# Zeroing and loads spread out, and the first attention's scores moved behind its products: a two-layer cross-attention with experts on one core

## The chip, the cores and the metric

One NeuronCore of a Trainium2 chip runs the whole program in one launch. The metric is device time in microseconds. The kernel before took 2064.93 us as the median of 3 runs (2061.94 to 2070.76).

## The reference

Two layers over 8 batches of 100 queries with width 256, each layer a cross-attention to 1444 keys of width 128 (16 heads of 128) and a feed-forward:

```python
x = x + L0_xattn(layernorm(x), ctx, mask)   # softmax(q k' / sqrt(128), masked) v, 8 key/value heads
x = x + L0_ffn(layernorm(x))                # ternary-quantised x times quantised weights
x = x + L1_xattn(layernorm(x), ctx)         # q and k RMS-normalised with gains, 16 key/value heads
x = x + L1_ffn(layernorm(x))                # 64 experts, top 6 of a softmax gate, and 2 shared experts

q = (hidden @ Wq).reshape(B, S, H, D)
scores = einsum('bhqd,bkhd->bhqk', q, k) * scale
attn = softmax(scores)
out = einsum('bhqk,bkhd->bqhd', attn, v).reshape(B, S, H * D) @ Wo
```

All of it is float32.

## The kernel before, in words

Everything is float32 computed as three products of halves (hi and lo parts in fp32r), so each value is rounded to hi by ScalarE and the rest, lo, is formed by VectorE. The attention works in the width of the context: Wq Wk' is folded into A (so queries have 128 columns per head) and Wv Wo into B. The stages follow each other: folding of A and B, `queries_phase`, `attention_phase` for layer 0 (74 to 695 us of the profiled execution); a seam that forms layer 1's weights and key norms; `queries_phase` and `attention_phase` for layer 1 (`rms` is true there); then the experts. Each is a block in which five engines run their own in-order queues, tied by semaphores.

**Queries.** TensorE forms the queries head by head: a first half (batches 0 to 3, heads 0 to 15, counted by `st_s`) and a second half. VectorE copies a head's result into `st`, a buffer with two slots of four heads; SP stores a full slot to DRAM (`keep`, L411 to L416), and the fifth to eighth head of the next round wait until the slot's store has landed (`kept`). SP also loads batch 0's context in two layouts, transposed (`load_T`) and natural (`load_N`), and for layer 1 POOL loads the first three tiles of side rows (`load_r`, the key norms) and stores the last key norms (`store_r`).

**Attention.** The 1600 query rows of a batch are 13 tiles of 128 (the last has 64). A *turn* u takes one tile through the engines, in a software pipeline (`step`, L812 to L824):

- TensorE: `scores` of tile u in three thirds of 512, 512 and 420 keys, three matmuls each (L734 to L736), into the banks `S`; `rest`: a third of the context products of a group of tiles (`context_product`, L764 to L769, 12 or 10 matmuls) and the 12 transposes of tile u-2 (`turn`, L750); `projections` of two or three heads (L779).
- VectorE, turn u, in this order: `take_o`, the division of a finished group by its softmax sums (L942), the sum into X, the split of q; `soft`, the maxima of tile u (L890, L896); the split of the natural context in turns 3 to 5 and of the next transposed context and mask in turn 12; then `reciprocals` and the lo parts of tile u-2 (`e_low`, L909 and L912).
- ScalarE: split of q, exponentials of tile u-1 (L1044), then the hi parts of tile u-2 (L1052).

Tiles are grouped in four: a group ends at tile `GROUP_LAST` = 2, 5, 8, 12. Its reciprocals are due in turn LAST+2, its context products in turns LAST+3, +4 and +5, its division in turn LAST+6, its projections in LAST+6 and LAST+7; turns of 13 and more are turns of the next batch. There is one bank `O` for the products, so the first product of a group waits for the division of the group before it:

```python
if j == 0 and (b > 0 or g > 0):
    pe.wait_ge(o_taken, 4 * b + g)
```

SP carries a batch's loads and the divisors' way through DRAM (`spread`: four writes, a wait, a broadcast read). At the end of layer 1 it also loads the shared experts' weights into the context's buffers (`load_shared`), which must wait until the last context is split, and waits for them. In layer 0's attention POOL fills the experts' rows in DRAM with zeros, 56 pieces of 1 MB (`Next.clear`, L1407), eight at the start of each of the first seven batches.

Of the kernel before, what the change touches and what calls it, by code (L numbers as in the profile page):

```python
# [14 lines left out]
NB = 8  # L15
# [5 lines left out]
H = 16  # L21
# [243 lines left out]
SLOTS_B = 3 * TILES_B  # L265
# [96 lines left out]
def queries_phase(k, tag, rms, xnT, A_hi, A_lo, ahead, qd, ctxT_in, ctxN_in, mask_in, r_in, Wq, ident, sc_d,  # L362
# [6 lines left out]
    xhi_s, xlo_s, mm, hi_s, st_s, lo_s, st_late, padded = (  # L369
        sem(n) for n in ("xhi", "xlo", "mm", "hi", "st", "lo", "st_late", "padded"))  # L370
# [8 lines left out]
    with ExitStack() as k.phase:  # L379
# [12 lines left out]
        with nc.Block() as block:  # L392
            @block.gpsimd
            def _(pool):
                pool.memset(ahead.ctxN_raw[:, KB - 1, :], 0.0).then_inc(padded, 1)
                if rms:
                    for tile in range(BUFS):
                        ahead.load_r(pool, r_in, 0, tile)
                    for n in (GROUPS_K - 2, GROUPS_K - 1):
                        store_r(pool, r_in.rearrange("(h b) k -> h (b k)", h=H), rT, n, r_stored)  # L400
                for s in spent:
                    pool.sem_clear(s)

            @block.sync
            def _(sp):
                ahead.load_T(sp, ctxT_in[0])
                if not rms:
                    ahead.load_mask(sp, mask_in[0])
                sp.wait_ge(padded, 1)
                ahead.load_N(sp, ctxN_in[0])  # L410

                def keep(s):
                    half, g = divmod(s, NG)
                    sp.wait_ge(st_late if half else st_s, HG * (g + 1))
                    sp.dma_start(qd[HALF * half:HALF * (half + 1), :, HG * Q * g:HG * Q * (g + 1)].rearrange("b c n -> c b n"),
                                 st[:, s % 2].rearrange("c b h q -> c b (h q)")).then_inc(kept[s % 2], 16)  # L416

                for s in range(NG):
                    keep(s)
                if rms:  # L420
                    sp.wait_ge(sc_taken, 2)
                    sp.dma_start(sc_d.rearrange("b (h q) -> (b h) q", h=H), scT[:]).then_inc(sc_stored, 16)
                    sp.wait_ge(sc_stored, 16)
                    sp.wait_ge(sc_zero, 1)
                    for i in range(full):
                        sp.dma_start(back[NB * i:NB * (i + 1), :], sc_d[:, 128 * i:128 * (i + 1)]).then_inc(sc_moved, 16)
                    sp.dma_start(back[NB * full:n_back, 0:64], sc_d[:, 128 * full:HB]).then_inc(sc_moved, 16)
                for s in range(NG, 2 * NG):
                    keep(s)
                if rms:  # L430
                    sp.wait_ge(sc_moved, 16 * TILES_B)
                    sp.wait_ge(r_stored, 16 * (CH - GK * (GROUPS_K - 2)))
# [153 lines left out]


def attention_phase(k, tag, rms, X, xnT, ident, identR, part, ahead, qd, Bw, sc_rows, ctxT_in, ctxN_in, mask_in, r_in,
                    following, routing, load_shared, spent, rden_d):

# [16 lines left out]
    with ExitStack() as k.phase:  # L609
# [22 lines left out]
        with nc.Block() as block:  # L632
            @block.sync
            def _(sp):
# [26 lines left out]
                for nb in range(1, NB):  # L661
                    b = nb - 1
# [14 lines left out]
                    spread(b, 1)  # L677
                    spread(b, 2)
                spread(NB - 2, 3)
                if load_shared:  # L680
                    sp.wait_ge(ctxT_split, 3 * NB)
                    sp.wait_ge(ctxN_split, 3 * NB)
                    load_shared(sp)
                for g in range(4):
                    spread(NB - 1, g)
                if following:
                    following.wait(sp)
                for i in range(2):
# [8 lines left out]
            @block.gpsimd  # L697
            def _(pool):
                pool.memset(den[:], 1.0).then_inc(zeroed, 1)
                if following:  # L700
                    following.zeros(pool)
                    for b in range(NB - 1):
                        pool.wait_ge(scores_taken, SLOTS_B * b + 1)
                        following.clear(pool, b, NB - 1)
                if routing:
                    routing.constants(pool)
                for s in spent:
                    pool.sem_clear(s)
                if rms:
                    for n in range(BUFS, NB * TILES_B + 10):  # L710
                        if n < NB * TILES_B:
                            pool.wait_ge(scores_taken, 3 * (n - BUFS + 1))
                            ahead.load_r(pool, r_in, n // TILES_B, n % TILES_B)
                        if routing:
                            for rb, copies in routing.steps_at(routing.POOL_AT, n):
                                if rb < NB - 2:
                                    for i in copies:
                                        routing.scatter(pool, rb, i)

            @block.tensor  # L720
            def _(pe):
# [89 lines left out]

                def step(b, lag):  # L812
                    for u in range(TILES_B):
                        for c in range(3):
                            scores(b, 3 * u + c)
                        if b == 0 and u == 0:
                            pe.wait_ge(zeroed, 2)
                        route(TILES_B * b + u)
                        if lag:
                            rest(b - 1, u + TILES_B)  # L820
                        rest(b, u)
                        if lag:
                            projections(b - 1, u + TILES_B)
                        projections(b, u)  # L824
# [283 lines left out]
SHARED = 2  # L1108
# [274 lines left out]
class Next:  # L1383
# [20 lines left out]
    def zeros(self, pool):  # L1404
        pool.memset(self.zero[:], 0.0).then_inc(self.zeroed, 1)

    def clear(self, pool, part, parts):  # L1407

        if part == 0:
            pool.wait_ge(self.zeroed, 1)  # L1410
        for i in range(self.pieces * part // parts, self.pieces * (part + 1) // parts):
            lo, hi = self.WIDTH * i, min(self.WIDTH * (i + 1), self.rows.shape[1])
            pool.dma_start(self.rows[:, lo:hi], self.zero[:, 0:hi - lo]).then_inc(self.cleared, 16)

    def wait(self, sp):
        sp.wait_ge(self.loaded, 64)
# [756 lines left out]
def attention_layer(k, layer, X, xnT, ident, identR, part, a, scratch, following=None, ready=None, experts=None,  # L2173
# [5 lines left out]
    t, kv, rms = f"l{layer}", (H // 2, H)[layer], bool(layer)  # L2179
    qd, sc_d, r_rows, rden_d = scratch  # L2180
    sources = [a[f"{n}{layer}"] for n in ("WqT", "WkT", "WvT", "Wo")]
    with ExitStack() as held:
# [4 lines left out]
        with ExitStack() as made:  # L2187
# [28 lines left out]
            spent.append(k.end_stage())  # L2216
            if first:
                first[0].close()
        routing = load_shared = None
        if experts:  # L2220
            rows_d, results_d, out = experts
            routing = Routing(k, lambda name, shape, dt=F32: hold(held, f"m_{name}", shape, dt), X, ident, a["gateT"], rows_d)
# [6 lines left out]
            def load_shared(sp):  # L2229
                for h in range(SHARED):  # L2230
                    sp.dma_start(sgu[:, h], a["wgu"][ROUTED + h]).then_inc(shared_in, 16)
                    sp.dma_start(sd[0:FC, h], a["wd"][ROUTED + h]).then_inc(shared_in, 16)
                sp.wait_ge(shared_in, 32 * SHARED)
        attention_phase(k, t, rms, X, xnT, ident, identR, part, ahead, qd, Bw, sc_rows, a["ctxT"], a["ctxN"], a["mask"],
                        r_rows, following, routing, load_shared, [s for _, sems in spent for s in sems], rden_d)
        rest.close()
        for stack, _ in spent:
            stack.close()
# [73 lines left out]
```

## Time and profile before

| | |
|---|---|
| median of 3 runs | 2064.93 us |
| profiled execution | 2065.57 us |
| its span | 2063.8 us |
| TensorE busy | 1936.5 us, 94% |
| weight loads on TensorE | 1642.8 us, 80% |
| VectorE busy | 1517.3 us, 74% |
| ScalarE busy | 1283.5 us, 62% |
| GpSimd busy | 509.3 us, 25% |
| DMA | 316.08 MB, mean 153 GB/s |
| first attention | 74 to 695 us |
| second attention | 1088 to 1716 us |

The profile is one execution. PE is TensorE's matmuls, PEld its weight loads, DVE is VectorE, ACT ScalarE, POOL GpSimd, SP the engine that issues most DMAs (SPq is its queue). A line number is one of the kernel before. Start times are microseconds from the start of the span. The end of a matmul is modelled, and matmuls overlap, so the distance between two starts is what one takes of the engine.

### The profile page before, as it was taken

Reading aid. Unit: us, or ns where it says so; the run is one execution under the profiler, and the core shown is the slowest. Engines: PE = TensorE matmul, PEld = TensorE weight load, DVE = VectorE, ACT = ScalarE, POOL = GpSimd, SP = SyncE. Lnnn points to the kernel's source line nnn. Section 1 sums busy time; section 2 is a strip of 40 time slices with the busy share of each in tenths; the row PEclk is TensorE's granted clock in tenths of the full one; section 3 lists DMA queues with packets and bytes.
Section 4 is the critical chain, followed back from the end, with each engine's and each line's share of the span. In section 5 each row is a group of like instructions: output and inputs, shape, how many; then the busy total and the mean of one; then the engine's idle time right before and its main releaser. Section 6 shows DMA issues by size and latency. Waiting matters only on the chain. (4 is left out here: it accounts for less than half of the span.)

```text
span 2063.8 us, 35834 instructions
## 1 busy us (share of the span) xinstructions
PE 1936.5 (94%) x10539; PEld 1642.8 (80%) x10539; DVE 1517.3 (74%) x4525; ACT 1283.5 (62%) x3102; POOL 509.3 (25%) x835
## 2 busy tenths in 40 slices
PE   6699999999999999999898999999999998999992
PEld 6588888888888877888677888888888886777661
DVE  5388878888887698877547888888888865555554
ACT  4377777767766587888447777777777762222220
POOL 0100000000000277776202213223223212233331
PEclk9899999999999999999999999999999999999996
DMA  5716515515510220010408566576566433999994
GB/s 183 299 61 225 190 51 217 202 51 206 209 32 13 90 94 24 24 57 4 139 34 216 159 173 172 156 182 171 157 181 171 130 105 89 264 311 314 306 301 162
DMA packets 142451, 316.08 MB, mean 153 GB/s; under 512 B 22154, under 2 KB 88074, under 8 KB 133450
## 3 DMA queue, kind: packets, MB, share of 16 engines
q1 hardware_dynamic: 107946, 162.73, 26.5%
q0 software_dynamic: 34336, 151.32, 23.3%
q8 instruction: 80, 1.31, 0.3%
q14 instruction: 89, 0.73, 0.1%
HBM read 221.87 MB, written 92.08 MB: 152 GB/s over the span
## 5 line engine op out<-in xcount | busy, mean ns | idle before, releaser
L912 DVE TENSOR_TENSOR l_e_lo<-l_T,l_e_hi 128x512 fp32r<-128x512 f32 (+3 forms) x624 | 368.4, 618 | 192.8 <-ACT l_e_hi L1052 192.7
L1052 ACT ACTIVATE l_e_hi<-l_T 128x512 fp32r<-128x512 f32 (+1 forms) x624 | 317.6, 581 | 308.9 <-PE l_T L750 308.8
L750 PE MATMUL l_T<-ident,l_E 128*128 128x128 f32 (+1 forms) x2496 | 301.4, 270 | 4.1 <-DVE l_e_lo L912 3.8
L1044 ACT ACTIVATE l_E<-l_E,l_negm 128x512 f32<-128x512 f32 (+1 forms) x416 | 298.2, 729 | 10.2 <-DVE l_negm L896 10.1
L750 PEld LDWEIGHTS l_T<-ident,l_E 128*128 128x128 f32 (+1 forms) x2496 | 276.2, 140 | 19.7 <-issue 9.4
L734 PE MATMUL l_S<-l_ctxT_hi,l_q_hi 128*128 128x512 f32 (+3 forms) x624 | 267.9, 429 | 20.4 <-DVE l_mx L890 17.7
L764 PE MATMUL l_O<-l_e_hi,l_ctxN_hi 128*128 128x384 f32 (+1 forms) x704 | 250.5, 356 | 22.9 <-DVE xnT L942 20.1
L766 PE MATMUL l_O<-l_e_hi,l_ctxN_lo 128*128 128x384 f32 (+1 forms) x704 | 242.6, 345 | 0.0
L765 PE MATMUL l_O<-l_e_lo,l_ctxN_hi 128*128 128x384 f32 (+1 forms) x704 | 242.2, 344 | 0.0
L1643 ACT ACTIVATE s_sq<-s_ps 128x512 f32<-128x512 f32 (+1 forms) x364 | 215.7, 599 | 38.8 <-PE s_ps L1551 13.4
L736 PE MATMUL l_S<-l_ctxT_hi,l_q_lo 128*128 128x512 f32 (+3 forms) x624 | 238.0, 381 | 0.0
L735 PE MATMUL l_S<-l_ctxT_lo,l_q_hi 128*128 128x512 f32 (+3 forms) x624 | 237.9, 381 | 0.0
L345 POOL DMA_DIRECT2D l_side<-r_rows x224 | 119.5, 540 | 426.0 <-DVE l_mx L890 416.8
L1715 DVE TENSOR_REDUCE s_ss<-s_sq 128x4 f32<-128x512 f32 (+2 forms) x364 | 185.0, 544 | 45.3 <-POOL s_sq L1525 44.8
L764 PEld LDWEIGHTS l_O<-l_e_hi,l_ctxN_hi 128*128 128x128 f32 x704 | 132.7, 188 | 46.4 <-DVE xnT L942 35.5
L734 PEld LDWEIGHTS l_S<-l_ctxT_hi,l_q_hi 128*128 128x128 f32 (+1 forms) x624 | 115.4, 185 | 48.2 <-DVE l_mx L890 18.4
L890 DVE CUSTOM_DVE_ANT_0 l_E<-l_S,l_side,l_sc_now 128x512 f32<-128x512 f32 (+1 forms) x208 | 150.8, 741 | 2.0 <-issue 1.1
L1549 PE MATMUL s_ps<-s_Wh,s_ch 128*128 128x512 f32 (+1 forms) x364 | 148.1, 407 | 2.3 <-POOL s_cl L1517 1.1
L1926 POOL DMA_INDIRECT result_rows<-ex_y,ex_to x101 | 98.1, 971 | 188.4 <-ACT ex_y L2060 186.5
L1551 PE MATMUL s_ps<-s_Wh,s_cl 128*128 128x512 f32 (+1 forms) x364 | 142.5, 392 | 0.0
L1550 PE MATMUL s_ps<-s_Wl,s_ch 128*128 128x512 f32 (+1 forms) x364 | 142.0, 390 | 0.0
L2115 DVE COPY ex_hidT<-ex_hid_ps 96x256 f32<-96x256 f32 (+1 forms) x117 | 48.2, 412 | 127.4 <-PE ex_hid_ps L1990 127.4
(303 smaller groups left out, 3894.7 us busy)
## 6 DMA issues: line engine op xcount, KB each, us to landing
token_rows<-zero POOLq DMA_DIRECT2D x56, 1024.0 KB, 13.4
ex_wgu<-in_wgu SPq DMA_DIRECT2D x101, 352.0 KB, 5.1
ex_wd<-in_wd SPq DMA_DIRECT2D x101, 192.0 KB, 6.8
l_side<-r_rows POOLq DMA_DIRECT2D x32, 564.1 KB, 4.6
ex_rows<-token_rows SPq DMA_DIRECT2D x101, 128.5 KB, 7.0
l_ctxT_raw<-in_ctxT SPq DMA_DIRECT2D x16, 722.0 KB, 4.6
l_ctxN_raw<-in_ctxN SPq DMA_DIRECT2D x16, 704.0 KB
l_rden_b<-rden_rows SPq DMA_DIRECT2D x48, 192.0 KB, 3.3
```

Source lines behind the costliest of these rows:

```text
L734: pe.matmul(out, qh, ctxT_hi[:, lo:lo + w], start=True, stop=False)
L735: pe.matmul(out, qh, ctxT_lo[:, lo:lo + w], start=False, stop=False)
L736: pe.matmul(out, ql, ctxT_hi[:, lo:lo + w], start=False, stop=True).then_inc(scores_ready, 1)
L750: ins = pe.transpose(T_ps[c][0:w, 128 * j:128 * j + rows], E[0:rows, buffer_of(b, t), lo:lo + w], ident[0:rows, 0:rows])
L764: pe.matmul(out, ctxN_hi[:, j, :], e_hi[:, j, lo:lo + w], start=(j == 0), stop=False)
L765: pe.matmul(out, ctxN_hi[:, j, :], e_lo[:, j, lo:lo + w], start=False, stop=False)
L766: ins = pe.matmul(out, ctxN_lo[:, j, :], e_hi[:, j, lo:lo + w], start=False, stop=False)
L912: dve.tensor_tensor(e_lo[:, TB * c:TB * c + n, at:at + rows], T_ps[c][:, 0:128 * n].rearrange("p (j q) -> p j q", j=n)[:, :, 0:rows], e_hi ...
L1044: act.activation(E[0:rows, buffer_of(b, t), lo:lo + w], said, ACT.Exp, bias=negm[0:rows, t:t + 1], accum_out=den[0:rows, kk, c:c + 1]).the ...
L1052: act.activation(e_hi[:, TB * c:TB * (c + 1), at:at + rows], T_ps[c][:, :].rearrange("p (j q) -> p j q", j=TB)[:, :, 0:rows], ACT.Copy).th ...
L1643: act.activation(sq[0:n, M * (i % 2) + m, :], ps[0:n, m, :], ACT.Square).then_inc(sq_s, 1)
L1715: dve.tensor_reduce(ss[0:n, i, HG * m:HG * (m + 1)], sq[0:n, M * (i % 2) + m, :].rearrange("p (h d) -> p h d", h=HG) [:, :, 0:HD if m < 2 ...
```

## The change

In the queries phase POOL's loads and stores of the second layer wait until the 16 heads of the first half are copied, and SP issues the four stores of the first half ahead of the natural context. In the attention phase SP issues the last batch's first divisors ahead of the shared experts' loads, and waits for those loads only after all divisors. The zeroing is issued in single pieces, each at its own point between the end of batch 0 and batch 6. In the first attention alone, a turn's scores stand behind its `rest`, ahead of its `projections`; the second keeps the order.

```diff
@@ queries_phase, POOL
                 if rms:
+                    pool.wait_ge(st_s, H)
                     for tile in range(BUFS):
                         ahead.load_r(pool, r_in, 0, tile)
@@ queries_phase, SP
-                sp.wait_ge(padded, 1)
-                ahead.load_N(sp, ctxN_in[0])
...
+                ahead.load_T(sp, ctxT_in[0])
+                if not rms:
+                    ahead.load_mask(sp, mask_in[0])
                 for s in range(NG):
                     keep(s)
+                sp.wait_ge(padded, 1)
+                ahead.load_N(sp, ctxN_in[0])
@@ attention_phase, SP
                 spread(NB - 2, 3)
+                spread(NB - 1, 0)
                 if load_shared:
                     sp.wait_ge(ctxT_split, 3 * NB)
                     sp.wait_ge(ctxN_split, 3 * NB)
                     load_shared(sp)
-                for g in range(4):
+                for g in range(1, 4):
                     spread(NB - 1, g)
+                if load_shared:
+                    sp.wait_ge(shared_in, 32 * SHARED)
@@ attention_phase, POOL
-                    for b in range(NB - 1):
-                        pool.wait_ge(scores_taken, SLOTS_B * b + 1)
-                        following.clear(pool, b, NB - 1)
+                    for i in range(following.pieces):
+                        pool.wait_ge(scores_taken, SLOTS_B + 4 * i)
+                        following.clear(pool, i)
@@ attention_phase, TensorE
                 def step(b, lag):
                     for u in range(TILES_B):
-                        for c in range(3):
-                            scores(b, 3 * u + c)
+                        if rms:
+                            for c in range(3):
+                                scores(b, 3 * u + c)
                         if b == 0 and u == 0:
                             pe.wait_ge(zeroed, 2)
                         route(TILES_B * b + u)
                         if lag:
                             rest(b - 1, u + TILES_B)
                         rest(b, u)
+                        if not rms:
+                            for c in range(3):
+                                scores(b, 3 * u + c)
                         if lag:
                             projections(b - 1, u + TILES_B)
                         projections(b, u)
@@ Next
-    def clear(self, pool, part, parts):
-
-        if part == 0:
+    def clear(self, pool, i):
+
+        if i == 0:
             pool.wait_ge(self.zeroed, 1)
-        for i in range(self.pieces * part // parts, self.pieces * (part + 1) // parts):
-            lo, hi = self.WIDTH * i, min(self.WIDTH * (i + 1), self.rows.shape[1])
-            pool.dma_start(self.rows[:, lo:hi], self.zero[:, 0:hi - lo]).then_inc(self.cleared, 16)
+        lo, hi = self.WIDTH * i, min(self.WIDTH * (i + 1), self.rows.shape[1])
+        pool.dma_start(self.rows[:, lo:hi], self.zero[:, 0:hi - lo]).then_inc(self.cleared, 16)
```

`SLOTS_B` is 39, the thirds of a batch; `scores_taken` counts the thirds whose maxima VectorE has formed.

## Rows read from the trace of the kernel before

**Rows 1.** Stages: stretch, length, busy us (instructions) of PE, PEld, DVE, ACT, POOL; PEclk, DMA, GB/s.

```profile
180.00:250.00 70.00, 68.84 (x407) 61.27 (x406) 58.03 (x168) 49.82 (x131) 4.20 (x8) 1.00 0.37 132
```

**Rows 2.** Waits, 110 to 700 us: who waited <- for whom: us, times, longest.

```profile
DVE l_e_lo L912 <- ACT l_e_hi L1052: 98.5, 71, 2.3
...
PEld l_O L764 <- DVE xnT L942: 16.8, 23, 0.8
```

**Rows 3.** Timeline of PE, batch 3, turns 5 and 6: start, us, engine, line, operation.

```profile
336.56 0.35 PE L736 MATMUL l_S<-l_ctxT_hi,l_q_lo 128*128 128x420 f32 x1
337.34 0.45 PE L764 MATMUL l_O<-l_e_hi,l_ctxN_hi 128*128 128x384 f32 x1 [0.42 <-DVE xnT L942]
...
344.12 0.33 PE L764 MATMUL l_O<-l_e_hi,l_ctxN_hi 128*128 128x384 f32 x1
...
346.21 1.47 PE L750 MATMUL l_T<-ident,l_E 128*128 128x128 f32 x12
347.51 1.03 PE L779 MATMUL l_Y<-l_B,xnT 128*100 128x256 f32 x4
348.19 0.58 PE L734 MATMUL l_S<-l_ctxT_hi,l_q_hi 128*128 128x512 f32 x1
```

**Rows 4.** Timeline of DVE, batch 3: turn 4, turn 12, and the half tile.

```profile
332.56 0.59 DVE L890 CUSTOM_DVE_ANT_0 l_raw<-l_S,l_side 128x420 f32<-128x420 f32 x1
...
333.26 0.68 DVE L858 TENSOR_TENSOR l_ctxN_lo<-l_ctxN_raw,l_ctxN_hi 128x512 fp32r<-128x512 f32 x1
333.86 0.15 DVE L923 TENSOR_REDUCE l_rden_now<-l_den 128x3 f32<-128x9 f32 x1
...
334.75 1.29 DVE L912 TENSOR_TENSOR l_e_lo<-l_T,l_e_hi 128x512 fp32r<-128x512 f32 x2
...
336.67 0.61 DVE L942 TENSOR_TENSOR xnT<-l_O,l_rden_b 128x448 f32<-128x448 f32 x1
...
380.90 0.67 DVE L353 TENSOR_TENSOR l_ctxT_lo<-l_ctxT_raw,l_ctxT_hi 128x512 fp32r<-128x512 f32 x1
...
385.13 1.27 DVE L912 TENSOR_TENSOR l_e_lo<-l_T,l_e_hi 128x512 fp32r<-128x512 f32 x2
...
394.70 0.71 DVE L912 TENSOR_TENSOR l_e_lo<-l_T,l_e_hi 128x256 fp32r<-128x256 f32 x2
```

**Rows 5.** Timeline of PE, second attention, batch 7, turns 7 to 9.

```profile
1664.88 0.35 PE L736 MATMUL l_S<-l_ctxT_hi,l_q_lo 128*128 128x420 f32 x1
1668.35 0.69 PE L764 MATMUL l_O<-l_e_hi,l_ctxN_hi 128*128 128x384 f32 x1 [3.12 <-DVE xnT L942]
...
1672.36 2.42 PE L750 MATMUL l_T<-ident,l_E 128*128 128x128 f32 x12
...
1675.29 0.59 PE L734 MATMUL l_S<-l_ctxT_hi,l_q_hi 128*128 128x512 f32 x1
```

**Rows 6.** Single microseconds, columns as in rows 1.

```profile
1667.00:1668.00 1.00, 0.00 (x0) 0.00 (x0) 0.27 (x1) 0.77 (x2) 0.00 (x0) 0.73 0.35 117
...
1674.00:1675.00 1.00, 1.00 (x8) 0.95 (x7) 0.76 (x2) 0.74 (x3) 0.00 (x0) 0.86 0.78 202
...
1012.00:1013.00 1.00, 0.00 (x0) 0.00 (x0) 0.00 (x0) 0.00 (x0) 0.00 (x0) 0.55 0.84 253
...
1100.00:1101.00 1.00, 0.10 (x1) 0.00 (x0) 0.07 (x1) 1.00 (x5) 0.00 (x0) 1.00 0.88 246
```

**Rows 7.** Timeline of POOL, start of the first attention.

```profile
76.64 4.44 POOL L1413 DMA_DIRECT2D token_rows<-zero  x8 [0.67 <-DVE l_mx L890]
```

**Rows 8.** DMA issues, 0 to 130 us: count, KB each, median us to landing.

```profile
l_q_raw<-q_rows SPq DMA_DIRECT2D x3, 192.0 KB, 24.3
```

**Rows 9.** Waits, 80 to 130 us.

```profile
PE l_S L734 <- DVE l_mx L890: 16.0, 1, 16.0
```

**Rows 10.** Waits, 1000 to 1060 us.

```profile
PE l1q_ps L445 <- DVE l1q_st L540: 6.1, 1, 6.1
```

**Rows 11.** Timeline of SP's queue, batch 7 of the second attention.

```profile
1657.19 1.20 SPq L649 DMA_DIRECT2D rden_rows<-l_rden_T  x4
```

More of the change, by code:

```diff
@@ L405, in _ @@
             def _(sp):
-                ahead.load_T(sp, ctxT_in[0])
-                if not rms:
-                    ahead.load_mask(sp, mask_in[0])
-                sp.wait_ge(padded, 1)
-                ahead.load_N(sp, ctxN_in[0])
                 def keep(s):
@@ L588, in attention_phase @@
 def attention_phase(k, tag, rms, X, xnT, ident, identR, part, ahead, qd, Bw, sc_rows, ctxT_in, ctxN_in, mask_in, r_in,
-                    following, routing, load_shared, spent, rden_d):
+                    following, routing, load_shared, shared_in, spent, rden_d):
     nc = k.nc
@@ L2218, in attention_layer @@
                 first[0].close()
-        routing = load_shared = None
+        routing = load_shared = shared_in = None
         if experts:
@@ L2232, in load_shared @@
                     sp.dma_start(sd[0:FC, h], a["wd"][ROUTED + h]).then_inc(shared_in, 16)
-                sp.wait_ge(shared_in, 32 * SHARED)
         attention_phase(k, t, rms, X, xnT, ident, identR, part, ahead, qd, Bw, sc_rows, a["ctxT"], a["ctxN"], a["mask"],
-                        r_rows, following, routing, load_shared, [s for _, sems in spent for s in sems], rden_d)
+                        r_rows, following, routing, load_shared, shared_in, [s for _, sems in spent for s in sems], rden_d)
         rest.close()
```

## The prediction

> **What bounds the kernel now.** I read the table of stages first. In the steady part of the first attention TensorE is busy 68.8 of 70 us and its clock is at the full level [rows 1], so nothing is won there but by taking work or waits off TensorE, and every wait added to TensorE adds to the end. The waits of that stage come next: TensorE waits only for VectorE's division of a finished group (xnT, L942), 23 times for 16.8 us in all, 0.73 us each, while VectorE itself waits 98.5 us for ScalarE's rounded transposes, which costs nothing [rows 2]. The timelines say how the two engines lie to each other. Of a turn's work on TensorE the scores take some 2.1 us, the context products 2.09 us (344.12 to 346.21), the transposes 1.30 us, two heads' projections 0.68 us [rows 3]. VectorE does the same turn in a fixed order: division if one is due, softmax maxima of this turn's scores, splits, reciprocals, then the remainders (L912) of the tile two turns back [rows 4].
>
> **The order in the first attention.** Before, a turn runs scores, products and transposes, projections. What VectorE does behind the last maxima is hidden under the next scores. After, it is products and transposes, scores, projections, so what follows the scores on TensorE is at once the next turn's product or transpose. No instruction is added or removed; what changes is what TensorE stands before while VectorE finishes. I count from the end of a turn's scores, with VectorE idle until they come (it was idle for products plus transposes, 3.4 us, and has nothing else in its queue). The maxima of the last third start 0.1 us later (an estimate; the hand-overs in the rows are 0.05 to 0.15 us). From there, by the starts in [rows 4]: 0.70 us to the next operation, 0.60 us if a third of the natural context is split, 0.89 us if reciprocals are due, 0.66 us a third of remainders and 1.92 us all three, 0.55 us the division (0.61 us for the wide group).
>
> *The division.* The first context product of a group (L764, j=0) waits for the division of the group before it (o_taken). For three of four groups both fall in the same turn number (8, 11, and 18 = 5 of the next batch), 23 times in the stage, which is the 23 of [rows 2]. Before, 2.1 us of scores stand ahead of that wait. After, nothing does: turns 4, 7 and 10 have no projections either, and each has reciprocals. Chain: 0.1 + 0.70 + 0.89 + 1.92 + 0.55 + 0.06 = 4.2 us after the scores' end. An unhindered product starts 0.16 us before the modelled end of the last score matmul (as at 344.12; the product at 337.34 started 0.6 us late by this measure [rows 3]). So TensorE stands 4.4 us; in turn 5, with a split and the wide group, 5.05 us. Sum: 16 x 4.4 + 7 x 5.05 = 106 us, less what the same waits cost before, 15 us.
>
> *Lesser waits, once in each batch but the last or the first (7 times).* Turn 0: VectorE's turn 12 carries the split of the next context and its mask, 4.23 us (380.90 to 385.13 [rows 4]), before the remainders that the transposes of turn 0 need; the last third is ready at 0.1 + 0.70 + 4.23 + 2.0 = 7.0 us, and TensorE, with 0.7 us of projections and 1.8 us of product, would have been there at 3.1: 3.9 us. Turn 1: no product and no projection ahead of the half tile's transposes, whose last third waits until 2.8 us instead of 0.5: 2.35 us. Turn 2: the product needs the first remainders of the half tile, 0.1 + 0.70 + 0.89 + 0.36 us [rows 4] against 0.6: 1.5 us. Turn 4: a split stands ahead of the remainders: 0.8 us. Together 8.55 x 7 = 60 us. The first three turns of batch 0 have no product to cover anything: 5 us more than now. The other turns have a product and usually projections ahead of the transposes and come out even.
>
> *TensorE's clock.* The nearest row is the one idle stretch of this length, at the end of the second attention: TensorE stands 3.12 us, and the following 12 products, 12 transposes and two heads take from 1668.35 to 1675.29, 6.94 us [rows 5], against 2.09 + 1.30 + 0.68 = 4.1 us plus a slow first matmul: 2.7 us more. The granted clock is 0.73 in the microsecond 1667 and 0.86 in 1674 [rows 6]: it fell to its 1.2 GHz level during the idle stretch and rose again in 1674. It also fell within the 6 us idle stretch at 1009 to 1015 (0.55 in the microsecond 1012), and it stayed at 1.00 through an idle of 1.7 us at 1100 [rows 6]. The new waits, 4.4 and 5.05 us, are nearer to the 3.1 and 6 us than to the 1.7. From both sides: 0 if it never falls, 2.7 us a time if as in [rows 5]. I take 2.3 for each of the 23, as a longer wait uses up more of the slow time idle, and 1.2 for the 3.9 us waits, which are broken into pieces: 53 + 8 = 61 us. The order so costs 106 - 15 + 60 + 5 + 61 = 217 us.
>
> On the clock the Trainium skill ("TensorE: Matmul & The Clock Gate", HAM oscillation) describes a loop in which every wait throttles the clock again and the burst behind it starts cold, the extra time being half of the throttled time. The trace agrees in kind: 2.7 us lost over some 5.9 us of work in [rows 5]. By the rule's half the clock's part would be 23 x 2.95 = 68 us instead of 53, an estimate from that page, and the total some 15 us later; it speaks against this change.
>
> **The transfers.** (1) The zeroing of the expert rows. Before, POOL issues 8 pieces of 1 MB at 76.6 us [rows 7]; batch 0's loads of q, issued behind them, take 24.3 us to land [rows 8], and ScalarE's split of q, then VectorE and the scores wait: TensorE stands 16.0 us [rows 9]. After, no piece is issued until batch 0 is over, then one in four thirds. What is left ahead of q is 3.1 MB of weights, context and mask, some 7 us at the rate at which POOL's 8 MB and these 3 MB passed before q landed (24.3 us [rows 8], with what was in flight); q then lands about when it is wanted. Gain 15 us, and 2.3 us for the clock that had fallen. The 56 pieces end at third 259 of 312, before the stage ends, and a piece of 2.5 us delays a later small load by no more than itself, which has turns to spare; cost 0, at most one such delay a batch, 7 us. (2) In the second layer's queries, SP's first store of q lay in a queue with the natural context, POOL's rows and its stores; the copy into the same buffer waited, and TensorE stood 6.1 us [rows 10]. After, only 0.7 MB of ctxT is ahead, and POOL starts when all 16 first copies are done, at a time when scores of queries are not waiting for any transfer: 6.1 + 1.8 for the clock = 8 us gained. POOL's loads then have 60 us before they are needed. In the first layer the same move gains at most 1 us; I take 0. (3) At the second attention's end SP waited for the shared experts' loads before it wrote the divisors of batch 7 at 1657.19 [rows 11]; the division came late, and this is the idle stretch of [rows 5]. After, the divisors go first: 3.1 us of idle less the 0.4 that such a wait has anyway, and 2.7 for the clock: 5.5 us gained. The shared weights are wanted 50 us later.
> Together 15 + 2.3 + 8 + 5.5 = 31 us. On (1), the Trainium skill ("DMA: Bandwidth & Descriptors", Issuing engines are not separate DMA queues) says that transfers of all issuing engines run on the same 16 engines and interleave, and [rows 8] agree, as a small SP load waited for POOL's; it leaves the sum as it is.
>
> **Sum.** The profiled execution took 2065.6 us around a span of 2063.8, the median is 2064.9, so they are one. 2065.6 + 217 - 31 = 2251, said as 2250 us.
>
> **Rivals.** *The clock holds.* If the idle stretches, each preceded by dense work, don't pull it down: 2250 - 61 = 2190 us. For it speaks that 1.7 us did nothing; against it that 3.1 us did. *The clock stays low through the stage.* If falls come so often that it seldom recovers, 610 us of dense work at 0.32 instead of 0.175 us a product would cost hundreds: above 2450 us. Against it: it was back at 1674 after the dense work of [rows 5], and some 15 us of dense work lie between two waits here. *The order is free, and only the transfers count.* This is the way to a faster kernel. VectorE's 98.5 us of waiting for ScalarE [rows 2] would go, since the rounded transposes now lie ready before the scores; if VectorE could then do the remainders ahead of the maxima, the division would be out of the way. It decides at a chain of 0.6 us or less behind the scores; the queue's order, maxima before remainders before division, makes it 4.2. It would give 2065.6 - 31 = 2034 us. *The lesser waits don't form* (only the 23 do): 2250 - 65 - 8 = 2177 us.
>
> **Numbers.** The forecast has 0.62, the clock holding 0.16, only the 23 waits 0.10, the clock low throughout 0.04, the free order 0.06, and 0.02 for no change at all. About 0.5% (10 us) is what a measurement can tell from none. The range from 2165 to 2300 holds the first three: below, both reduced cases with a little off (the waits 15% shorter is 25 us); above, every wait, the lesser ones too, paying 2.7 us for the clock and the waits a tenth longer. Faster 0.05, same 0.01, slower 0.94.
>
> **What would show it.** Right: PE at L764 waiting for xnT 23 times with some 4 to 5 us each, L750 waiting for L912 in turns 0 and 1; a batch of the first attention some 28 us longer than now's 77 (620 us over 8); granted clock below 0.9 in its windows; VectorE waiting for L736 and no longer for L1052; no 16 us wait at 85 us, none for q_rows at 1008, none at 1665; from the second layer's start on, durations as before. Wrong: the 23 waits at 1 us or less (the order), clock 1.00 with long waits (the clock's term), or a wait for loads in the middle batches (the spread zeroing).

## The result: 2251 us, 8.9% slower

The changed kernel takes 2250.99 us as the median of 4 runs (2242.25 to 2255.78), the kernel before 2065.61 beside it (4 runs). The ratio is 1.0891, 95% interval 1.0844 to 1.0938. The profiled execution after took 2242.25 us, the shortest of the four; TensorE's mean granted clock was 0.959 in it and 0.953 to 0.958 in the other three, 0.983 in the profiled one of before. A line number below is one of the kernel whose run is read; after the change the division is at L949, the remainders at L919, the products at L767 and the transposes at L753.

Where the time went is read first from the starts of the maxima in either attention. These are the rows of the line that forms them, before and after; the last two numbers of the times are the first and the last start. Before:

```profile
L890 DVE CUSTOM_DVE_ANT_0 l_E<-l_S,l_side x208: 673/682/692, 75.1 to 684.5; 128x512 f32<-128x512 f32 x96, 64x512 f32<-64x512 f32 x8
L890 DVE CUSTOM_DVE_ANT_0 l_E<-l_S,l_side,l_sc_now x208: 726/742/752, 1088.5 to 1694.8; 128x512 f32<-128x512 f32 x96, 64x512 f32<-64x512 f32 x8
```

After:

```profile
L897 DVE CUSTOM_DVE_ANT_0 l_E<-l_S,l_side x208: 678/692/693, 75.9 to 875.4; 128x512 f32<-128x512 f32 x96, 64x512 f32<-64x512 f32 x8
L897 DVE CUSTOM_DVE_ANT_0 l_E<-l_S,l_side,l_sc_now x208: 727/742/752, 1269.7 to 1870.8; 128x512 f32<-128x512 f32 x96, 64x512 f32<-64x512 f32 x8
```

| stretch | before | after | difference |
|---|---|---|---|
| to the first maxima | 75.1 us | 75.9 us | +0.8 us |
| first attention (75.1 to 684.5; 75.9 to 875.4) | 609.4 us | 799.5 us | +190.1 us |
| seam and second queries | 404.0 us | 394.3 us | -9.7 us |
| second attention | 606.3 us | 601.1 us | -5.2 us |
| the rest of the span | 369.0 us | 369.7 us | +0.7 us |
| span | 2063.8 us | 2240.5 us | +176.7 us |

All of the loss is in the first attention. Its 190.1 us are the cost of the new order, 204.0 us against the run with the transfers alone (595.5 us for the same stretch, below), less 13.9 us that the zeroing in single pieces gave. In the steady part of that attention, the same stretch as [rows 1] after the change:

```profile
180.00:250.00 70.00, 56.59 (x301) 50.62 (x299) 42.96 (x122) 38.34 (x97) 3.73 (x7) 0.89 0.36 133
```

TensorE is busy 56.6 us of 70 where it was busy 68.8, with 301 matmuls instead of 407, and its clock is at 0.89. It stands and is slow. The waits from 110 to 870 us after the change (who waited <- for whom: us, times, longest) say for whom:

```profile
DVE l_E L897 <- PE l_S L739: 280.5, 97, 6.6
ACT l_e_hi L1059 <- PE l_T L753: 158.2, 44, 5.9
ACT l_E L1051 <- DVE l_negm L903: 150.7, 89, 2.3
PEld l_O L767 <- DVE xnT L949: 108.4, 23, 5.2
PE l_O L767 <- DVE xnT L949: 100.2, 23, 4.8
PE l_T L753 <- DVE l_e_lo L919: 38.4, 35, 3.2
...
PE l_O L767 <- DVE l_e_lo L919: 9.4, 7, 1.4
```

The 23 waits for the division are the same 23 as in [rows 2], 4.7 us each on the weight load instead of 0.73. Behind them stand 35 waits of transposes and 7 of products for VectorE's remainders. VectorE in turn now waits 280.5 us for scores (0.2 us before) and has no row of waiting for ScalarE's rounding, where it had 98.5 us: its free time has moved from between maxima and remainders to ahead of the maxima, where it helps nobody.

One such wait, batch 3, turn 5. TensorE's timeline:

```profile
399.67 0.35 PE L739 MATMUL l_S<-l_ctxT_hi,l_q_lo 128*128 128x420 f32 x1
404.83 0.69 PE L767 MATMUL l_O<-l_e_hi,l_ctxN_hi 128*128 128x384 f32 x1 [4.82 <-DVE xnT L949]
405.32 0.52 PE L768 MATMUL l_O<-l_e_lo,l_ctxN_hi 128*128 128x384 f32 x1
405.64 0.52 PE L769 MATMUL l_O<-l_e_hi,l_ctxN_lo 128*128 128x384 f32 x1
```

VectorE's timeline over the same stretch:

```profile
400.11 0.59 DVE L897 CUSTOM_DVE_ANT_0 l_raw<-l_S,l_side 128x420 f32<-128x420 f32 x1
...
400.81 0.68 DVE L865 TENSOR_TENSOR l_ctxN_lo<-l_ctxN_raw,l_ctxN_hi 128x512 fp32r<-128x512 f32 x1
401.41 0.15 DVE L930 TENSOR_REDUCE l_rden_now<-l_den 128x3 f32<-128x9 f32 x1
...
402.28 1.25 DVE L919 TENSOR_TENSOR l_e_lo<-l_T,l_e_hi 128x512 fp32r<-128x512 f32 x2
...
404.17 0.61 DVE L949 TENSOR_TENSOR xnT<-l_O,l_rden_b 128x448 f32<-128x448 f32 x1
```

The scores end at 400.02. From there: 0.09 to the last maxima, 0.70 to the split, 0.60, 0.87 for the reciprocals, 1.89 for the remainders, 0.61 for the division, and TensorE goes on 0.05 us later, 4.81 us after it stopped. Each piece is as in [rows 4]. And the clock, in single microseconds (PEclk is the third number from the end):

```profile
402.00:403.00 1.00, 0.00 (x0) 0.00 (x0) 0.97 (x4) 1.00 (x4) 0.00 (x0) 0.69 1.02 418
409.00:410.00 1.00, 1.00 (x10) 1.00 (x9) 0.00 (x0) 0.34 (x1) 0.00 (x0) 0.90 0.00 0
```

It fell to 1.2 GHz in the microsecond 402, some 2.4 us into the standstill, and rose at the beginning of 409, so the products after the wait came every 0.32 us instead of 0.175, as in [rows 5]. By the profile's record of the clock it fell 24 times in the first attention after the change: once with each of the 23 waits and once in the filling of the pipeline; it fell once there before. In turns 5 and 11 it fell during the wait, in turn 8 only 0.3 to 0.5 us after TensorE was at work again. In all it was low for 133 us, and TensorE was at work in 98 of them.

### The profile page after: what moved, and what is told of

It is laid out like the page before. It is cut to its first block and busy times, and to the rows that moved or that the text cites. A ratio compares the mean times of both kernels' runs of the same rounds, so it can differ in the third digit from the quotient of the medians.

```text
span 2240.5 us, 35834 instructions
## 1 busy us (share of the span) xinstructions
PE 1993.5 (89%) x10539; PEld 1683.6 (75%) x10539; DVE 1526.8 (68%) x4525; ACT 1295.3 (58%) x3102; POOL 510.1 (23%) x835
## 5 line engine op out<-in xcount | busy, mean ns | idle before, releaser
L919 DVE TENSOR_TENSOR l_e_lo<-l_T,l_e_hi 128x512 fp32r<-128x512 f32 (+3 forms) x624 | 366.8, 615 | 90.4 <-ACT l_e_hi L1059 90.3
L767 PE MATMUL l_O<-l_e_hi,l_ctxN_hi 128*128 128x384 f32 (+1 forms) x704 | 277.3, 394 | 123.6 <-DVE xnT L949 109.2
L753 PE MATMUL l_T<-ident,l_E 128*128 128x128 f32 (+1 forms) x2496 | 314.4, 272 | 48.0 <-DVE l_e_lo L919 44.8
L897 DVE CUSTOM_DVE_ANT_0 l_E<-l_S,l_side 128x512 f32<-128x512 f32 (+1 forms) x208 | 143.5, 691 | 293.3 <-PE l_S L739 293.2
L753 PEld LDWEIGHTS l_T<-ident,l_E 128*128 128x128 f32 (+1 forms) x2496 | 280.6, 142 | 78.3 <-issue 35.0
L737 PE MATMUL l_S<-l_ctxT_hi,l_q_hi 128*128 128x512 f32 (+3 forms) x624 | 261.7, 419 | 4.6 <-DVE l_T L1011 1.7
L769 PE MATMUL l_O<-l_e_hi,l_ctxN_lo 128*128 128x384 f32 (+1 forms) x704 | 259.5, 369 | 0.0
L768 PE MATMUL l_O<-l_e_lo,l_ctxN_hi 128*128 128x384 f32 (+1 forms) x704 | 258.2, 367 | 0.0
L767 PEld LDWEIGHTS l_O<-l_e_hi,l_ctxN_hi 128*128 128x128 f32 x704 | 144.3, 205 | 149.7 <-DVE xnT L949 124.7
L1419 POOL DMA_DIRECT2D token_rows<-zero x57 | 30.8, 541 | 643.6 <-DVE l_mx L897 643.6
L768 PEld LDWEIGHTS l_O<-l_e_lo,l_ctxN_hi 128*128 128x128 f32 x704 | 145.4, 207 | 3.7
L769 PEld LDWEIGHTS l_O<-l_e_hi,l_ctxN_lo 128*128 128x128 f32 x704 | 145.1, 206 | 2.8
```

Source lines behind the costliest of these rows:

```text
L737: pe.matmul(out, qh, ctxT_hi[:, lo:lo + w], start=True, stop=False)
L753: ins = pe.transpose(T_ps[c][0:w, 128 * j:128 * j + rows], E[0:rows, buffer_of(b, t), lo:lo + w], ident[0:rows, 0:rows])
L767: pe.matmul(out, ctxN_hi[:, j, :], e_hi[:, j, lo:lo + w], start=(j == 0), stop=False)
L768: pe.matmul(out, ctxN_hi[:, j, :], e_lo[:, j, lo:lo + w], start=False, stop=False)
L769: ins = pe.matmul(out, ctxN_lo[:, j, :], e_hi[:, j, lo:lo + w], start=False, stop=False)
L897: dve.tensor_tensor_reduce(to, S_ps[c][0:rows, 0:w], side[0:rows, buffer_of(b, t) if rms else 0, lo:lo + w], scale, -3.0e38, ALU.mult if r ...
```

## The experiments

**The order alone, and the transfers alone.** Two kernels that split the change in two. The first is the kernel before with the scores moved (the TensorE part of the diff), the second the changed kernel with that part undone.

> The kernel before with the scores of the first attention behind products and transposes, and none of the transfers moved. Theory (order and transfers act by themselves, the order costs some 215 us and the transfers give back some 30): 2066 + 215 = 2281 us, between 2265 and 2295; the 16 us wait of the first scores stays. Rival A (part of the cost is the zeroing in single pieces disturbing the loads of each batch of the first attention): the order alone costs less than the whole change, below 2250 us. In the trace the theory expects 23 waits of TensorE for the division of some 4.5 us, as after.

Measured: 2273.29 us, ratio 1.0987 (1.0964 to 1.1010), so +205 us against 2068.7 beside it, a little below the forecast and inside its bounds. TensorE's waits for the division, without the first batch's:

```profile
PE l_O L764 <- DVE xnT L946: 96.1, 22, 4.8
PE l_T L750 <- DVE l_e_lo L916: 38.3, 35, 3.2
PE l_O L764 <- DVE l_e_lo L916: 9.4, 7, 1.4
```

These are the changed kernel's own to 0.1 us (it has 96.1, 38.4 and 9.4 over the same part), and this kernel has neither single-piece zeroing nor moved stores. Rival A, that the zeroing disturbs the loads, falls. The clock fell 27 times here; of the seven waits of 3.24 us in turn 0 one went with a fall, in the changed kernel none.

> The changed kernel with the old order of the first attention: scores, products and transposes, projections. Theory: 2066 - 31 = 2035 us, between 2027 and 2043, with 15 to 18 us of it in the first batch of the first attention, some 8 in the second layer's queries, some 5 at the end of the second attention. Rival A (the spread zeroing disturbs loads): above 2050 us, with new waits for loads in the middle batches.

Measured: 2042.94 us, ratio 0.9877 (0.9861 to 0.9894): -25.7 us, at the slow end of what was expected. The two parts add up to 205 - 26 = 179 against 185 measured for both by their medians; 3 us of the difference are between the two medians of the kernel before, 2065.61 and 2068.68. The first attention took 595.5 us in it (starts 77.2 and 672.7) instead of 609.4, the stretch to the second attention 397.1 instead of 404.0, the second attention 600.7 instead of 606.3. A batch in the middle of the first attention takes 76.2 us with and without the spread zeroing.

**The division one turn earlier.**

```diff
                     for g in range(4):
-                        if u == GROUP_LAST[g] + NORMALISE:
+                        if u == GROUP_LAST[g] + NORMALISE - (0 if rms else 1):
                             take_o(b, g)
```

> The changed kernel with VectorE's division of a group one turn earlier in the first attention (at the start of turn LAST+5, where VectorE is idle until the scores come, and the group's last products stand ahead of those scores). Theory: the 23 waits for the division go. What is late next is the first third of remainders of the group's last tile, which the same product needs: 0.1 + 0.71 + 0.89 + 0.66 us behind the scores, so TensorE still stands 2.6 us, 3.2 us in turn 5, 64 us in all instead of 104. Waits that short pull the clock down seldom (seven of 3.2 us after the change did not), which takes most of some 46 us more. So 2251 - 40 - 40 = 2170 us, between 2150 and 2195. Rival B (the division is the last thing late, nothing else behind it): 2251 - 104 - 46 = 2101 us. Rival C (the new order costs by its shape and not by these waits): above 2230 us.

Measured: 2216.07 us (ratio 1.0703, 1.0673 to 1.0734), 35 us less than the changed kernel and 46 more than expected. The waits, without the first batch's:

```profile
PE l_O L767 <- DVE l_e_lo L919: 45.4, 22, 2.5
...
PE l_O L767 <- issue: 21.0, 7, 3.0
```

The half about the waits holds: none for the division. In its place TensorE waits for the first remainders, 2.47 us in 16 of the 23 places (15 of the 22 waits of the first row; the other seven are those of turn 2) and 3.00 us in the seven of turn 5, which stand in the row without a releaser: there the first third of remainders, started at 393.76, was done just ahead of the product at 394.51. That is 60.5 us, forecast 64. The half about the clock fails. Single microseconds at a wait of 3.00 us (from 391.51) and one of 2.47 us (from 414.04):

```profile
394.00:395.00 1.00, 0.49 (x2) 0.52 (x3) 1.00 (x3) 1.00 (x4) 0.00 (x0) 0.52 1.07 434
...
417.00:418.00 1.00, 1.00 (x8) 1.00 (x7) 0.68 (x2) 0.33 (x2) 0.00 (x0) 0.96 0.34 132
421.00:422.00 1.00, 1.00 (x7) 0.95 (x6) 0.00 (x0) 0.78 (x2) 0.00 (x0) 0.83 0.06 22
```

After the wait of 2.47 us the clock fell in the microsecond 417, when TensorE was already at work again, and stayed low until 421. Over the stage it fell 37 times, more often than with the longer waits, and was low for 133 us in all, as long as after the change; but TensorE was at work in 128 of them, where it had been in 98. The 23 waits are 40 us shorter, and the time 35 us by the medians and 28 us between the two profiled executions: nothing came from the clock, which took part of the gain back.

**TensorE kept busy while it waits.** The wait stays, and TensorE turns the identity into a bank of scores that has been read.

```diff
                     if j == 0 and (b > 0 or g > 0):
+                        if not rms and g < 3:
+                            pe.wait_ge(scores_taken, SLOTS_B * b + 3 * (GROUP_LAST[g] + 2) + 1)
+                            keep_turning(pe, S_ps[0][:, 0:128], ident, (40, 34, 34)[g])
                         pe.wait_ge(o_taken, 4 * b + g)
```

> The changed kernel with TensorE doing idle transposes of the identity (34, 34 and 40 of them, some 3.7 to 4.3 us) into a free bank of scores while it stands before the division; the wait itself stays. Theory: the wait's length stays and only the clock changes: its falls in the first attention, 24 after the change, all but vanish, and the time is 23 times some 2.0 us shorter, 2251 - 46 = 2205 us, between 2190 and 2220. Rival D (the clock falls for another reason, or costs nothing at the places where it is low): 2245 to 2260 us. If the idle transposes last longer than the wait, some of the gain is lost.

Measured: 2215.22 us, ratio 1.0706 (1.0688 to 1.0723). That is 36 us less than the changed kernel with every wait in place (26 us between the profiled executions, of which the changed kernel's is its fastest); rival D falls, and the forecast of 46 was 10 too high. The 40 idle transposes of turn 5, the first product behind them, and the clock there:

```profile
393.58 4.53 PE L107 MATMUL l_S<-ident 128*128 128x128 f32 x40
...
398.56 0.45 PE L770 MATMUL l_O<-l_e_hi,l_ctxN_hi 128*128 128x384 f32 x1 [0.44 <-DVE xnT L952]
...
397.00:398.00 1.00, 1.00 (x11) 0.87 (x8) 1.00 (x4) 0.76 (x3) 0.00 (x0) 1.00 0.67 271
```

The clock stays at 1.00 and the products come at full rate. It fell 12 times in the stage, none at a division: 11 of these falls are at turns 0 and 1 of the batches, where the lesser waits stand and where the changed kernel's clock had stayed up: seven with the 3.23 us wait of turn 0, four behind that of turn 1. So 36 us is what the clock cost at the 23 waits less what came back at the others.

**The other engines' queues in the same order.** TensorE as after the change; VectorE divides in turn LAST+5 and forms the remainders ahead of the maxima, ScalarE rounds ahead of the exponentials, all in the first attention only. The edit is shortened here to the steady turn.

```diff
 # VectorE, a turn
                         before(b, u)              # take_o at LAST+5
+                        if not rms:
+                            if lag:
+                                remainders(b - 1, u + TILES_B)
+                            remainders(b, u)
                         for c in range(3):
                             soft(b, 3 * u + c)
 # ScalarE, a turn
+                        if not rms:
+                            if lag:
+                                rest(b - 1, u + TILES_B)
+                            rest(b, u)
                         exponentials(b, u)
```

> The changed kernel, TensorE's order kept, with the queues of the other two engines brought into the same order in the first attention: VectorE divides a group in turn LAST+5 and forms the remainders of tile u-2 ahead of the maxima of tile u; ScalarE rounds tile u-2 ahead of the exponentials of tile u-1. Theory (the cost is VectorE's queue order, by which division and remainders stand behind the maxima of scores that TensorE now makes last): the waits of TensorE for the division and for the remainders go, but for some 2 to 3 us a batch in turn 1, where the context's split is in front; the clock stays up; the time is that of the transfers alone plus that, 2048 us, between 2035 and 2065. Rival C (scores behind the products cost by their shape, however the other queues stand): above 2150 us. Rival E (a cycle through ScalarE's exponentials becomes the bound): 2100 us and more, with TensorE waiting for the exponentials.

Measured: 2059.04 us, ratio 0.9968 (0.9954 to 0.9981) to the kernel before. That is 192 us less than the changed kernel with the same order on TensorE. Rivals C and E fall: scores behind the products cost little when the other queues follow. Which of the three moves is needed was not separated; the run with the division alone moved shows that the division is not enough. TensorE's largest wait of the stage:

```profile
PE l_T L753 <- DVE l_e_lo L919: 17.4, 22, 1.9
```

It is the wait in turn 1 that was forecast, 1.9 us long. The clock falls six times in the stage, each time 1.1 to 2.9 us after such a wait, with TensorE at work. The kernel is still 16 us slower than the transfers alone, 11 more than I expected: the forecast had the clock staying up, and 23.6 us of TensorE's work ran at the low clock. In this form the new order gains nothing.

**The division in VectorE's idle time, old order.** The transfers moved, the first attention in its old order, and in both attentions:

```diff
 def before(b, u):
-                    for g in range(4):
-                        if u == GROUP_LAST[g] + NORMALISE:
-                            take_o(b, g)
 def after(b, u):
+                    for g in range(4):
+                        if u == GROUP_LAST[g] + NORMALISE - 1:
+                            take_o(b, g)
                     for g in range(4):
                         if u == GROUP_LAST[g] + 2:
                             reciprocals(b, g)
```

> The transfers moved, the old order of the first attention, and in both attentions the division of a group moved on VectorE from the start of turn LAST+6 to turn LAST+5, between the maxima and the reciprocals, where VectorE waits for ScalarE's rounding anyway. Theory: the 46 waits for the division, some 0.6 to 0.7 us each, nearly all go and the division lies in idle time of VectorE: 2043 - 20 = 2023 us, between 2012 and 2032. Rival F (the division waits there for products not yet done and holds the remainders up): 2040 us or more, with TensorE waiting for the remainders.

Measured: 2014.00 us, ratio 0.9752 (0.9736 to 0.9769): 2.5% faster than the kernel before and 29 us faster than the transfers alone, 9 us more than expected. VectorE in turn 7, and the steady part of the first attention:

```profile
333.67 0.56 DVE L945 TENSOR_TENSOR xnT<-l_O,l_rden_b 128x384 f32<-128x384 f32 x1 [0.57 <-PE l_O L772]
334.14 0.15 DVE L926 TENSOR_REDUCE l_rden_now<-l_den 128x3 f32<-128x9 f32 x1
...
180.00:250.00 70.00, 69.85 (x414) 63.08 (x413) 60.37 (x172) 52.20 (x136) 4.78 (x9) 1.00 0.46 174
```

VectorE now waits 0.57 us for the product in a place where it has time, TensorE is busy 69.85 us of 70 (68.84 in [rows 1]) and no wait of TensorE for the division is left in either attention. The first attention takes 581.9 us instead of 595.5, the second 584.0 instead of 600.7. It is the kernel to keep.

**The transfers one by one.** The zeroing in single pieces alone:

> The kernel before with the zeroing in single pieces alone. Theory: of the 26 us that the transfers gave, 14 are this one, by the first attention's length with and without (609 and 596 us): 2068.7 - 14 = 2055 us, between 2050 and 2060; the wait for the first q falls from 16 us to some 2. Rival G (the first attention got shorter because of the earlier stores or the later natural context): 2063 to 2071 us.

Measured: 2053.13 us, ratio 0.9949 (0.9928 to 0.9970), -13.7 us; rival G falls. The waits in the first batch, to be read beside [rows 9]:

```profile
ACT l_q_hi L1020 <- DMA l_q_raw<-q_rows: 2.2, 1, 2.2
PE l_S L734 <- DVE l_mx L890: 2.2, 1, 2.2
```

The 16 us wait is 2.2 us now, and not gone.

POOL held, SP's order as before:

> The kernel before with POOL's loads and stores of the second layer's queries held until the 16 first copies are done; SP's order as before. If POOL's 2.3 MB in front of the first store of q made its landing late, the wait of the copy for q_rows at 1008 us (6.9 us) goes or falls below 1 us. If the natural context ahead of the store in SP's queue did it, the wait stays near 6 us. I expect below 1 us.

Measured: 2060.84 us in a single run. No wait for q_rows is left at VectorE's copies; TensorE waits 0.7 us in all for them, instead of the 6.1 us of [rows 10].

SP's order alone:

> The kernel before with SP's stores of the first half ahead of the natural context in both layers' queries, POOL not held. POOL's 2.3 MB are issued before the first store of q, and holding them alone took the whole wait away. If the queue ahead of the store is one pool of bytes, taking 0.7 MB of some 3.7 MB out shortens the landing by some 2 us and the copy still waits 4 to 6 us for q_rows near 1008 us. If SP's own queue order was enough, the wait is below 1 us. I expect 4 to 6 us, and a time of 2064 to 2069 us.

Measured: 2066.19 us in a single run, and

```profile
DVE l1q_st L539 <- DMA q_rows<-l1q_st: 3.2, 1, 3.2
```

Half of the 6.9 us is left, somewhat less than I expected. Holding POOL takes the wait away by itself; putting the natural context behind the stores halves it.

The last batch's first divisors ahead of the shared experts' loads, alone:

> The kernel before with the last batch's first divisors ahead of the shared experts' loads. Theory: the idle stretch of 3.1 us at 1665 and the low clock behind it go, 5.5 us, and nothing else changes: 2067 - 5.5 = 2061.5 us, between 2058 and 2064. If the shared weights then come late, the experts' first products wait and the time is 2067 us or more.

Measured: 2062.68 us, ratio 0.9978 (0.9964 to 0.9992), -5 us. SP's queue and the waits for the division in the last batch, beside [rows 11] and [rows 5]:

```profile
1644.93 1.19 SPq L649 DMA_DIRECT2D rden_rows<-l_rden_T  x4
1649.74 0.34 SPq L652 DMA_DIRECT2D l_rden_b<-rden_rows  x1
1650.48 0.36 SPq L2234 DMA_DIRECT2D l_ctxT_raw<-in_wgu  x1
...
PE l_O L767 <- DVE xnT L945: 1.2, 2, 0.7
```

The divisors are written 12 us earlier, the shared loads start 0.3 us later than they did (1650.14), and the long wait is gone.

## Why the prediction held, step by step

*The order.* The mechanism was right and is shown: the same 23 waits, the chain with the pieces that were read off [rows 4], the lesser waits in turns 0, 1, 2 and 4, and a kernel with the same order on TensorE but other queues on the other engines that loses nearly nothing. Forecast +217 us; the order alone measured +205, and the first attention's stretch grew by 204.0 us against the transfers alone.

A steady batch shows where the forecast was off. After the change one begins at 269.02 and the next at 371.44, 102.4 us, and with the transfers alone at 219.76 and 296.00, 76.2 us: 26.2 us more, where the forecast's terms make 28.5.

*The 23 waits.* Forecast 4.4 and 5.05 us; the rows have 4.16 and 4.81. Both are right, as the rows count from the modelled end of the last score, and a product that waits for nothing starts 0.16 us before that end. By the distance of starts TensorE stands 4.32 and 4.97 us. Less the 0.6 us that such a wait cost before, the three of a batch cost 11.8 us more; the forecast's terms make 11.9.

*The lesser waits.* They too have to be read from starts, since the 12 transposes behind them run only as the thirds of remainders come, and that isn't in the rows of waits. A product of turn 3 with its transposes and the first score behind it, all unhindered, then turn 0 and turn 4:

```profile
390.25 0.36 PE L769 MATMUL l_O<-l_e_hi,l_ctxN_lo 128*128 128x448 f32 x1
390.45 1.47 PE L753 MATMUL l_T<-ident,l_E 128*128 128x128 f32 x12
391.68 0.47 PE L737 MATMUL l_S<-l_ctxT_hi,l_q_hi 128*128 128x512 f32 x1
...
366.18 0.33 PE L772 MATMUL l_O<-l_e_lo,l_ctxN_lo 108*128 108x384 f32 x1
369.74 1.95 PE L753 MATMUL l_T<-ident,l_E 128*128 128x128 f32 x12 [3.23 <-DVE l_e_lo L919]
371.44 0.48 PE L737 MATMUL l_S<-l_ctxT_hi,l_q_hi 128*128 128x512 f32 x1
...
395.58 0.37 PE L772 MATMUL l_O<-l_e_lo,l_ctxN_lo 108*128 108x448 f32 x1
396.11 1.95 PE L753 MATMUL l_T<-ident,l_E 128*128 128x128 f32 x12 [0.17 <-DVE l_e_lo L919]
397.81 0.48 PE L737 MATMUL l_S<-l_ctxT_hi,l_q_hi 128*128 128x512 f32 x1
```

From the product to the score it is 1.43 us unhindered, 5.26 in turn 0 and 2.23 in turn 4. So turn 0 costs 3.8 us (forecast 3.9) and turn 4 0.8 (0.8). In the same way turn 1 costs 2.5 (2.35) and turn 2 1.7 (1.5): 8.8 us a batch where 8.55 were forecast.

*The clock.* This is the term that was mis-sized. What is left of the 26.2 us is 5.6 us a batch; the forecast had 8.1, in the stage 61 us. Behind the three waits of batch 3 TensorE worked at the low clock from 404.8 to 409.2, from 429.7 to 433.1 and from 452.3 to 457.0. That is 12.4 us of work at 0.32 instead of 0.175 us a product, which makes an estimate of 5.6 us, or 1.9 us a wait where I had taken 2.3. By the same working the 98 us of slow work in the whole stage cost 44 us. The kept-turning kernel, 36 us faster, gives 1.6 us a wait, with 11 new falls elsewhere against it. The other part of the miss is turn 0: I had counted 8 us for its waits, taken as 3.9 us long and so on the side of those that pull the clock down, and none of the seven did, while 23 of 23 longer ones did. A shorter wait isn't a safe one for that: I took it so for the division one turn earlier, where waits of 2.47 us went with falls and those of turn 0 did as well, and the 46 us by which that forecast missed are this step. The prediction said a granted clock below 0.9; it was 0.89 in the steady 70 us and 0.92 over the whole stretch.

The Trainium skill ("TensorE: Matmul & The Clock Gate", HAM oscillation) describes a loop in which each round's wait throttles the clock again, and puts the extra time at half of the throttled time. The trace agrees in kind at the 23 waits and not at the seven of turn 0; by the half, 98 us of slow work would cost 49 us, an estimate from that page.

*The transfers.* Forecast -31 us, measured -26. Zeroing: -17.3 forecast, -13.7 measured; the first loads of q took 8.4 us to land and still held TensorE for 2.2 us. Second queries: -8 forecast; the stretch between the attentions is 9.7 us shorter in the changed kernel and 6.9 us in the transfers alone, and the wait is gone. The last batch: -5.5 forecast, -5 measured, and -5.2 for the whole second attention in the changed kernel. No disturbance by the spread zeroing in the middle batches was found.

*The sum.* That 2251 meets a median of 2251.0 is in part luck: the order's term was 12 us too high and the transfers' gain 5 us too high, which cancels in part, and single executions of the changed kernel are 13 us apart, by their clocks: 0.953 instead of 0.959 is 27 us more at the low level, some 12 us of time by the working above. Its profiled execution, the fastest, is 9 us below the forecast.

## What to carry to other kernels

When one engine's work within a turn is put in a new order, list for each of the other engines what it does behind the moved step and ahead of what the first engine wants next; if their in-order queues stay as they are, that whole tail becomes a wait, however idle they are elsewhere. Moving a 0.55 us instruction into a place where its engine waits anyway was worth more (29 us) than all transfers together (26 us) here, and it could be read from the same rows: a wait that occurs 46 times for 0.7 us, with idle time of the awaited engine just ahead. And price a new TensorE wait with the clock: 5.6 of the 26.2 us that a batch grew by were the slow work behind the waits. Where a wait can't be taken away, one that is only shortened may give back less than its length: with the division early the clock took part of the gain.

## What the runs showed of the hardware

TensorE's granted clock doesn't go by the length of a single wait here. Of the seven waits of 3.24 us in turn 0 none went with a fall in the changed kernel, one with the order alone, and all seven with idle transposes in the 23 other waits, and again with the division early, during the wait or within 1.8 us behind it. It fell with waits of 2.47 us, and six times after a wait of 1.9 us, most often when the work had resumed. With the division early it fell 37 times against 24 with waits nearly twice as long, and was low for the same 133 us. All waits of 4.16 us and more in which TensorE stood idle went with a fall. What decides for the shorter ones is not shown. Idle transposes in the 23 waits held it at 1.00 there and saved 36 us. How often it is low also differs between executions of one kernel: the four of the changed kernel had mean clocks from 0.953 to 0.959 and times from 2242 to 2256 us, the highest clock with the shortest time.

POOL's transfers reach SP's: a copy waited 6.9 us for a store of SP's that was issued behind 2.3 MB of POOL's and 1.4 MB of SP's own. With POOL's held back the wait was gone; with 0.7 MB of SP's own moved behind the store 3.2 us of it were left.
